# A two-layer language-model tower on one core: GpSimd's order of clips and weight pieces in the first attention, and slot-table transfers paced through the shared expert

### Which function is being tuned?

```python
h = _L0_tok_ref(x, ...)                            # embedding, projection, position
h = h + _L0_attn_ref(_layernorm(h), ...)           # 16 heads, causal softmax over 512 keys
h = h + _L0_ffn_ref(_layernorm(h), ...)
h = h + _L1_attn_ref(_layernorm(h), ...)
h = h + _L1_ffn_ref(_layernorm(h), ...)

def _L1_ffn_ref(x, router_w, experts_bias, w1, w3, w2, sw1, sw3, sw2):
    ...
    shared_out = einsum('tsh,shd->td', silu(sg) * su, sw2)   # shared expert, 512 hidden
    rw, sel = top_k(xf @ router_w.T + experts_bias, 2)       # 2 of 8 experts per token
    ...
    moe_out = einsum('te,teh,ehd->td', cw, eo, w2)           # routed experts
    return moe_out + shared_out
```

### Which lines change?

In the first attention, POOL's order within a unit becomes clip 0, upper part, clips 1 and 2, lower part, clip 3; before it was upper part, clip 0, lower part, clips 1, 2 and 3. SyncE issues the load of the next piece ahead of the stores of the last one. In the shared expert, POOL waits before each of the 64 table transfers for a count of `acth`: transfer k (from 0) waits until 8 + 4k/5 (rounded down) of the 64 steps have been rounded, so that the last waits for 58. The amount of work is the same.

```diff
             for u in range(NU + 3):
+                if u >= 3:
+                    triangle(u - 3, 0)
                 if u < n_pieces:
                     upper(pool, u)
                 if u >= 3:
-                    triangle(u - 3, 0)
+                    triangle(u - 3, 1)
+                    triangle(u - 3, 2)
                 if u < n_pieces:
                     lower(pool, u)
-                if u >= 3:
-                    triangle(u - 3, 1)
-                    triangle(u - 3, 2)
...
                 if u >= 1:
                     maxima_out(u - 1)
+                if 1 <= u < n_pieces - 1:
+                    sp_load(sp, u + 1)
                 if 1 <= u <= n_pieces:
                     sp_store(sp, u - 1)
-                if 1 <= u < n_pieces - 1:
-                    sp_load(sp, u + 1)
...
-    def pool_scatter(self, pool):
+    def pool_scatter(self, pool, s_steps, first):
         pool.wait_ge(self.s["slots"], 4)
         for t in range(NT):
             for n in range(2):
+                pool.wait_ge(s_steps, first + (2 * t + n) * 4 // 5 + 1)
                 pool.indirect_dma_start(...)
...
-            sort.pool_scatter(pool)
+            sort.pool_scatter(pool, s["acth"], 2 * HB)
```

### Where does the old version spend its time?

How to read it: one execution, slowest core, us unless ns; L and a number is a source line. 1 busy time by engine, 2 the same in 40 slices (tenths; PEclk the granted TensorE clock), 3 DMA queues, 4 the chain that set the end, 5 groups by cost and what they waited for, 6 DMA issues and landing times. The chain is left out here.

```text
span 1549.4 us, 29479 instructions
## 1 busy us (share of the span) xinstructions
PE 1263.1 (82%) x9695; PEld 982.4 (63%) x9696; DVE 851.4 (55%) x1794; ACT 661.5 (43%) x1260; POOL 664.5 (43%) x616
## 2 busy tenths in 40 slices
PE   6887999998987958935998865239969999989996
PEld 3654555555546747724676745139957888878886
DVE  4996677677827849976553954014423333333332
ACT  3881556555655544411444741013413333333332
POOL 6855657666361314784000004730013454444553
PEclk9995799889989977866999988559989999999999
DMA  1588799889400025644452200000026434455331
GB/s 51 187 259 256 213 233 253 232 234 259 113 3 1 1 71 165 182 151 98 114 112 83 97 33 14 1 7 34 28 104 213 129 54 128 109 149 131 52 54 19
DMA packets 122865, 179.26 MB, mean 116 GB/s; under 512 B 26052, under 2 KB 83820, under 8 KB 122772
## 3 DMA queue, kind: packets, MB, share of 16 engines
q1 hardware_dynamic: 105876, 159.62, 35.1%
q0 software_dynamic: 16896, 18.44, 7.3%
HBM read 104.73 MB, written 74.31 MB: 116 GB/s over the span
## 5 line engine op out<-in xcount | busy, mean ns | idle before, releaser
L1635 DVE TENSOR_REDUCE att_top<-att_psS 128x4 f32<-128x512 f32 (+2 forms) x192 | 195.1, 1039 | 75.4 <-PE att_psS L1522 75.1
L2785 POOL DMA_INDIRECT out<-ffn1c_y,ffn1c_table x72 | 113.3, 1574 | 179.1 <-ACT ffn1c_y L2898 106.9
L2774 POOL DMA_INDIRECT ffn1c_rows<-normed_rows,ffn1c_table x72 | 71.1, 987 | 152.7 <-DVE ffn1c_gate L2946 127.9
L2926 DVE TENSOR_TENSOR ffn1c_hid<-ffn1c_psG,ffn1c_sil 128x512 f32<-128x512 f32 x72 | 49.8, 692 | 144.5 <-PE ffn1c_psG L2826 144.5
L1606 ACT ACTIVATE att_prob<-att_psS 128x1024 f32<-128x1024 f32 (+1 forms) x96 | 83.8, 886 | 78.3 <-PE att_psS L1536 78.2
L1516 PE MATMUL att_psS<-pairs_ka,pairs_qa 48*128 48x384 f32 (+3 forms) x512 | 106.1, 423 | 8.3 <-DMA pairs_ka<-k_parts 4.1
L2826 PE MATMUL ffn1c_psG<-ffn1c_w_h,ffn1c_xh 128*128 x288 | 97.8, 421 | 10.0 <-DMA ffn1c_w_l<-experts_lo 5.0
L1606 ACT ACTIVATE pairs_part<-att_psS 128x1024 f32<-128x1024 f32 (+1 forms) x96 | 83.3, 887 | 49.2 <-PE att_psS L1536 49.2
L1536 PE MATMUL att_psS<-pairs_qa,pairs_ka 50*128 50x256 f32 (+3 forms) x512 | 94.3, 412 | 3.6 <-DVE att_top L1635 1.0
L2662 DVE TENSOR_TENSOR ffn1b_act_f<-ffn1b_psG,ffn1b_sil 128x256 f32<-128x256 f32 x64 | 27.2, 425 | 126.6 <-remote 68.9
L2605 PE MATMUL ffn1b_psG<-ffn1s_xh,ffn1s_w_h 128*128 (+1 forms) x256 | 55.4, 300 | 45.5 <-issue 40.1
(11 more groups left out here) (397 smaller groups left out, 3550.6 us busy)
## 6 DMA issues: line engine op xcount, KB each, us to landing
prep_raw<-in_w_all SPq DMA_DIRECT2D x27, 512.0 KB, 7.0
experts_hi<-ffn0w_room SPq DMA_DIRECT2D x27, 512.0 KB, 3.8
experts_lo<-prep_lo SPq DMA_DIRECT2D x27, 512.0 KB, 4.5
ffn1c_w_h<-experts_hi SPq DMA_DIRECT2D x8, 1536.0 KB
ffn1c_w_l<-experts_lo SPq DMA_DIRECT2D x8, 1536.0 KB
qkv_near<-near_keys SPq DMA_DIRECT2D x32, 320.0 KB, 4.2
q_parts<-pairs_part SPq DMA_DIRECT2D x8, 1024.0 KB
k_parts<-pairs_part SPq DMA_DIRECT2D x16, 512.0 KB
```

Source lines behind the costliest of these rows:

```text
L1635: dve.tensor_reduce(dst, src, AX.X, ALU.max).then_inc(s["max"], 1)
L2774: pool.indirect_dma_start(out=rows[:, t.buf, :], out_offset=None, in_=dram["rows"], in_offset=bass.IndirectOffsetOnAxis(ap=table[:, t.valu ...
L2785: pool.indirect_dma_start(out=rows_out, in_=y[:, t.buf, :], in_offset=None, out_offset=bass.IndirectOffsetOnAxis(ap=table[:, t.value:t.val ...
L2926: dve.tensor_tensor(hid[:, t.par, :], psG[:, t.par, 1, :], sil[:, t.par, :], ALU.mult).then_inc(s["act"], 1)
```

### How fast was the old version?

| what | value |
|---|---|
| time, median of 3 runs | 1543.54 us (1539.15 to 1547.63) |
| the profiled execution: its own time, its span | 1551.09 us, 1549.4 us |
| TensorE matmul busy over the span | 1263.1 us (82%) |
| VectorE, ScalarE, POOL busy | 851.4, 661.5, 664.5 us |
| slot-table transfers (L2434) | 64, first at 945.7 us, last at 1026.0 us, POOL 967 ns each |
| POOL clips of the first attention (L1439) | 128, about 0.63 us each |
| last matmul group of the shared expert, slot table read back | about 1145.3 us, 1151.6 us |

### Faster or slower?

Faster: a run takes 5.7% less time than it did.

The kernel takes 1455.51 us after the change, against 1544.87 us before: ratio 0.9429, 95% interval 0.9404 to 0.9455, so 89 us less. The profiled executions show 1450.0 and 1549.4 us, 99 us apart; that of before was one of the longer ones. The rest is spread over the other stages, about 3 us of it in the routed experts.

A forecast was written before the change was run, and what follows sets the result against it. The prediction took TensorE to bound the shared expert's stage from end to end, so its losses lie on the path. From 1543.5 us it took off 68 us there and 3 us in the first attention: 1472 us, range 1457 to 1502 us.

The forecast's parts named there:

- the attention's term: First attention: the second clip moved ahead of the lower part and an earlier piece load, together 3 us.
- TensorE's matmul waits for POOL's clips: First attention: TensorE waits 9.1 and 5.9 us for POOL's clips; the second clip still stands behind the upper part.
- the load: First attention: the piece's load starts a little earlier, counted within the 3 us.
- The shared expert: 68 us forecast: Shared expert: pacing the table transfers removes 68 of 78 us of stall, some 10 left at loop entry and behind transfers.
- The loss: Shared expert: 184 matmuls in 100 us would have taken 22 us undisturbed, so about 78 us lost, on the path.
- The spacing: Shared expert: one table transfer every 1.25 steps of 2.2 us, so one per 2.7 us instead of 1.27 us.
- The comparison with the routed experts: Routed experts bear one indirect transfer per 2.6 us, of larger rows, beside a TensorE 93% busy.
- The burst of small table writes: Shared expert: 64 back-to-back table transfers, whose small writes were taken to delay the engines' instructions, about 78 us lost.
- queue behind the burst: Shared expert: the engines' instructions, which arrive by DMA too, queue behind the small table writes.
- The "issue" waits: Shared expert: TensorE waits of 40.1 and 29.5 us, read as held by neither data nor another engine, so by instructions.
- The strongest way to the other side: Each transfer holds up instructions 1.3 us anywhere, returning 78 us; late clips add some 10: 1553 us; slower given 0.03.

### Why the prediction missed: the attention's term was ten times too small

The main cause of the gain is the one that was forecast: the burst of 64 table transfers had brought the whole core to a stand in the shared expert, and pacing them against the stage's own steps takes that away. With the pacing alone the kernel took 1487.4 us against 1543.4 us before, 57 us by the ratio. The rest is the first attention: with its new orders alone the kernel took 1515.1 us, 30 us less. Together that is 87 us of the 89 us measured. The prediction, 1472 us with a range from 1457 to 1502 us, had 68 us and 3 us; the time came out at 1455.5 us, just below the range. That it came so near is partly luck, as two errors partly cancel: the shared expert gave 11 us less than forecast and the attention 27 us more.

**The first attention: 3 us forecast, 30 us measured. This step failed.** The forecast took TensorE's matmul waits for POOL's clips, 9.1 and 5.9 us, as all that was to be had, and a fifth of them as the gain, since the second clip would still stand behind the upper part. Two things were missed:
- The clip waits cost more than their own length. In the trace before, TensorE waited 1.82 us for a clip four times, and after three of these waits its granted clock stood at 0.50 (1.2 GHz) for 10 to 14 us. The clock averaged 0.90 from 150 to 410 us before, and 1.00 with the attention's change alone. By matmuls per us in stretches at full clock and over all, an estimate gives about 13 us of the profiled gain to the waits and 21 us to the clock.
- The order mattered more than the position of one clip suggests. Where a weight piece landed late, as at 279 us, the upper part, clip 0, the lower part and clip 1 all shifted with it. POOL's new order alone, with pieces as late as before (38 us of waits, 36 us before), gave 23 us; the earlier load alone gave 13 us, because POOL then waited 31.7 us for the store that frees the buffer instead. The forecast counted the load as almost nothing.

**The shared expert: 68 us forecast, 57 us measured.** The loss was read rightly from the windows (184 matmuls in 100 us, against 616 in 75 us), and so was the fact that it lay on the path. Three steps under it did not hold:
- The spacing was worked out upside down, as one transfer per 1.25 steps or 2.7 us. The code issues 5 transfers in 4 steps; the 64 went out from 910.2 to 1035.1 us, one per 2.0 us on average, for the most part in groups of five 1.3 to 1.6 us apart with a gap of 4 to 5 us behind each. The comparison with the routed experts, one per 2.6 us, was thus with a lighter load. While the paced transfers ran, 18 us of loss stayed instead of 10 us (888 matmuls in 125.9 us, which at 8.21 per us take 108 us), 6.9 us of it in one wait beside VectorE's plan for the routed experts.
- "The burst of small table writes" does not act by its bytes. With 16 entries in a transfer instead of 128 the stage was no shorter (224 us against 220 us), and the core came back 90.6 us after the first issue against 89.9 us.
- That the engines' instructions "queue behind the burst" is not borne out. Each transfer's packets began to move within about 2 us of the start of its issue, the last at 1027.8 us, and the core came back at 1035.6 us with no packet moving in between. One block of instructions moved during the whole stall (8 KB at 988 us).

So it is shown that the back-to-back transfers make the stall and that pacing them ends it, but not by what path they hold the engines: that stays open. The "issue" waits, 40.1 and 29.5 us, say only that TensorE waited for nothing else that the profile shows, and they went away with the pacing. The Trainium skill, "Runtime: NRT & Kernel Launch", section "Instruction fetch mechanics", says that each engine's sequencer fetches its instructions by a DMA queue of its own in blocks of 16 KiB, and that a taken branch out of the blocks at hand waits for such a fetch. The trace agrees as to the block: the instruction queue q8 moved 53 packets and 0.87 MB, 16.4 KB each. That such a fetch held the engines no run here shows: q8 moved nothing during the stall.

The strongest way to the other side, that every transfer holds the core for its own 1.3 us wherever it stands, did not come about: paced, 64 of them cost at most the 18 us that were lost while they ran.

### What carries over to other kernels?

Pace a run of small indirect transfers against the progress of the stage that they run beside, and count transfers, not bytes: an eighth of the entries bought nothing here, the spacing bought 57 us. Where an engine's queue mixes work that TensorE waits for with work for later, put the former first even if it means that the latter runs late, and look at the granted clock behind each wait before pricing it: waits of 15 us in all came with some 21 us (an estimate) lost at the lower clock here. And when a spacing is read from index arithmetic, write down the first few values.

### What did the runs show of the hardware?

- 64 indirect transfers issued by POOL back to back, one per 1.27 us, kept the core from its pace for 89.9 us from the first issue; with 16 entries of 8 bytes in each instead of 128, one per 1.14 us, it was 90.6 us. Both moved 2048 packets, and the last of them 8 and 17 us before the core came back. POOL's own issue was 0.84 us against 0.97 us. Paced at one per 2.0 us on average, the 64 cost at most 18 us.
- After three of four waits of 1.82 us TensorE's granted clock stood at 0.50 for 10 to 14 us; in the case at 286 us it did so although the engine was fully busy again from then on. After the fourth wait it did not fall.
